# Two normalised depthwise convolutions: another place for conv 2's scale and shift in VectorE's order

### Which function is being tuned?

```python
def _gn(v, G=32, eps=1e-5):
    g = v.reshape(B_, G, C_ // G, H_, W_)
    m = jnp.mean(g, axis=(2, 3, 4), keepdims=True)
    s = jnp.var(g, axis=(2, 3, 4), keepdims=True)
    return ((g - m) / jnp.sqrt(s + eps)).reshape(v.shape)

x = x + conv(_gn(x), k)           # layer 1: depthwise 3x3, pad 1
w_sym = 0.25 * (w + rot90(w) + rot180(w) + rot270(w))
x = x + conv(_gn(x), w_sym)       # layer 2: depthwise 7x7, pad 3
```

### What was edited?

The call that computes conv 2's scale and shift, five VectorE instructions on 128x4 values once a unit, stands behind the addition of conv 2's result and ahead of the statistics of x. Before, it stood behind conv 1's eviction and the statistics.

```diff
                 if t <= NCH + 1:
                     add_conv2(t - 6, at)
+                n = t - 3
+                if real(n) and n % CPU_ == 0:
+                    scale_and_shift(1, n // CPU_)
 
                 n = t + 4
                 if real(n):
...
                     v.tensor_tensor(MQ1[:, :, 1], MQ1[:, :, 1], MSQ[:], ALU.add).then_inc(mq_ready, 1)
 
-                n = t - 3
-                if real(n) and n % CPU_ == 0:
-                    scale_and_shift(1, n // CPU_)
                 n = t - 4
                 if real(n):
                     dve.wait_ge(high_gathered[n % 2], ((at(n) - n % 2) // 2 + 1) * HIGH_LANDED)
```

### What does the profiler show before the change?

The page is one execution under the profiler, slowest core; times in us unless marked ns, Lnnn a source line. Parts: engine busy times, 40 slices in busy tenths (PEclk is TensorE's granted clock), DMA queues, the critical chain, the costliest instruction groups (busy, mean ns, idle before and its releaser), DMA issues.

```text
span 3070.6 us, 76368 instructions
## 1 busy us (share of the span) xinstructions
PE 2858.3 (93%) x28676; PEld 1824.7 (59%) x28676; DVE 2793.0 (91%) x5244; ACT 2166.6 (71%) x3969; POOL 2176.3 (71%) x2322
## 2 busy tenths in 40 slices
PE   4789999999999999999999999999999999999996
PEld 2456666666666656666666666666666656666663
DVE  6769999999999999999999999999999989999985
ACT  4757777777777777767777777777777767777771
POOL 5657677677677677777777767767777767777773
PEclk9889999999999999999999999999999999999997
DMA  8998988888888888888888888888888888888866
GB/s 240 235 246 241 239 239 231 237 236 235 238 234 236 231 223 236 239 228 233 240 235 236 238 233 237 233 232 238 235 237 228 241 224 236 231 235 234 238 166 177
DMA packets 966560, 712.44 MB, mean 232 GB/s; under 512 B 102958, under 2 KB 904750, under 8 KB 966126
## 3 DMA queue, kind: packets, MB, share of 16 engines
q1 hardware_dynamic: 511534, 383.52, 46.4%
q10 hardware_dynamic: 405504, 201.38, 22.5%
q0 software_dynamic: 49152, 122.65, 16.1%
HBM read 259.73 MB, written 220.81 MB: 156 GB/s over the span
## 4 chain that ended last, share of the span: by engine, by line
DVE 47%; PE 22%; POOL 13%; ACT 6%; DMA 5%; issue 4%; SPq 2%; ACTq 1%; DVEq 0%; POOLq 0%
PE PS L750 13%; POOL H L653 12%; DVE X L493 12%; DVE BN L485 9%; DVE X L457 9%; PE PS L783 8%; DVE BT L516 7%; DMA BT<-H 5%; DVE H L473 4%; ACT Z L546 4%; DVE MSQ L504 1%; DVE MQ L506 1%; SPq L246 1%; ACT H L563 1%; DVE TMP L428 1%
## 5 line engine op out<-in xcount | busy, mean ns | idle before, releaser
L750 PE MATMUL PS<-H,BAND 128*128 128x512 f16 x6912 | 1569.4, 386 | 19.6 <-POOL H L675 9.8
L750 PEld LDWEIGHTS PS<-H,BAND 128*128 128x128 f16 x6912 | 1018.6, 150 | 551.2 <-issue 106.4
L783 PE MATMUL PS<-BT,BAND 118*32 118x512 f16 x21504 | 1273.6, 393 | 54.1 <-DMA BT<-H 23.6
L675 POOL TENSOR_TENSOR H<-Z,H 128x512 f16<-128x512 f32 x768 | 833.0, 1095 | 360.6 <-ACT Z L566 356.2
L783 PEld LDWEIGHTS PS<-BT,BAND 118*32 118x32 f16 x21504 | 776.5, 132 | 500.7 <-issue 165.3
L653 POOL TENSOR_SCALAR H<-X,RB 128x512 f16<-128x512 f32 x768 | 915.8, 1201 | 219.0 <-DVE RB L447 197.4
L589 ACT ACTIVATE DUMP<-X 128x512 bf16<-128x512 f32 x768 | 475.9, 621 | 546.1 <-DVE X L493 434.3
L563 ACT ACTIVATE H<-X,RB 128x512 f16<-128x512 f32 x768 | 617.9, 805 | 78.3 <-DVE H L473 76.1
L566 ACT ACTIVATE Z<-X,RB 128x512 f32<-128x512 f32 x768 | 616.4, 803 | 0.0
L667 POOL DMA_DIRECT2D BT<-H x768 | 403.1, 530 | 286.7 <-PE PS L783 194.4
L516 DVE COPY BT<-BT 39x4256 f16<-39x4256 f16 x384 | 555.1, 1446 | 54.1 <-DMA BT<-H 42.7
(11 more groups left out here) (48 smaller groups left out, 367.6 us busy)
## 6 DMA issues: line engine op xcount, KB each, us to landing
X<-in_x SPq DMA_DIRECT2D x768, 256.0 KB, 4.5
out_y<-X ACTq DMA_DIRECT2D x768, 256.0 KB, 5.5
BT<-H POOLq DMA_DIRECT2D x384, 162.1 KB, 4.9
BT<-H POOLq DMA_DIRECT2D x384, 149.6 KB, 5.1
BT<-H SPq DMA_DIRECT2D x576, 99.8 KB
BT<-H SPq DMA_DIRECT2D x384, 62.3 KB
BT<-H SPq DMA_DIRECT2D x192, 83.1 KB
rows<-v_all SPq DMA_DIRECT2D x8, 1638.0 KB, 13.7
```

Of the source, the lines that this page charges most:

```text
L675: g.tensor_tensor(part(H1, n, 1, img, O1, P1), Z[:, img, :].rearrange("p (c w) -> p c w", c=CC), part(H1, n, 0, img, O1, P1), ALU.subtract ...
L750: last = mm(PA[:, ch, :], band[:, j, ws, :], data[:, :, O1 - 1 + j:O1 - 1 + j + W], start=k == 0, stop=k == 3 * K1 - 1)
L783: last = mm(banks2(n)[b * BL:(b + 1) * BL, ch, :], band[:, j, :], rows, start=j == 0, stop=j == K2 - 1, tile_position=(0, b * BL))
```

### How fast was the old version?

| what | value |
|---|---|
| median of three runs | 3067.88 us |
| the profiled execution: its own time | 3072.41 us |
| its span | 3070.6 us |
| mean granted TensorE clock | 0.973 of full speed |
| TensorE (PE) matmul busy | 2858.3 us, 93% |
| VectorE (DVE) busy | 2793.0 us, 91% |
| GpSimd (POOL) busy | 2176.3 us, 71% |
| ScalarE (ACT) busy | 2166.6 us, 71% |
| DMA moved | 712.44 MB, mean 232 GB/s |
| chain that ended last | DVE 47%, PE 22%, POOL 13%, ACT 6%, DMA 5% |

### What did the forecast say?

The prediction took VectorE's order, with its own waits between conv 2's scale and shift and the sums of x, to set the pace; 45 + 29 = 74 us saved gave 2994 us, range 2945 to 3055 us.

### What happened to the run time?

Change in run time: -4.2%.

The kernel takes 2942.48 us after the change (median of four runs, 2938.5 to 2943.82), against 3068.36 us before: a ratio of 0.9583, with a 95% interval from 0.9564 to 0.9601. That is 126 us less. The profiled execution has a span of 2940.9 us against 3070.6 us.

A forecast was written before the change was run, and what follows sets the result against it.

The forecast's parts named there:

- VectorE paces the kernel there, through TensorE's stall for the sums of x: Around the change VectorE's order sets the pace: TensorE stands still for its sums of x, 120.2 us, 1.9 us a unit.
- The scale comes about 5 us earlier, GpSimd starts about 3 us earlier: Conv 2's scale ready near 1534 instead of 1538.97 us; GpSimd, idle 3.09 us for it, starts its high parts 3.1 us earlier.
- The subtraction stops waiting for GpSimd: VectorE's subtraction of the low parts no longer waits for GpSimd: 67.2 us, 1.05 us a unit; two thirds counted, 45 us.
- The copies come nearer 2.56 us: VectorE's copies inside the block tile shorten from 3.46 us towards 2.56 us: up to 58 us, half counted, 29 us.
- Some comes back as waits for the gathers' DMAs: Part of VectorE's saving returns as DMA waits, 1.06 us already showing ahead of the copies; hence only 74 us counted.
- The later eviction is hidden: Conv 1's eviction on VectorE ends 1 us later, near 1539 us; TensorE wants its banks at 1540.59 us, so no cost.

### Why was the prediction wrong: the direction and the mechanism held, the size was held too low?

The forecast was 2994 us, with a range from 2945 to 3055 us; 2942.5 us was measured, 126 us gained where 74 were forecast. The step that failed is the cut of the sum from 125 us (67.2 us of the subtraction's waiting and up to 58 us of slower copies) to 74 us, for waits that were to come back, together with the missing term for the subtraction's own slower pace. The main cause of the gain is that GpSimd gets conv 2's scale earlier, so its high parts (L653) are through before VectorE's copies inside the block tile (L516) and subtraction of the low parts (L473) begin. With the change in place and GpSimd alone held back to its old moment, the kernel took 3083.3 us, 15 us more than before the change.

- **VectorE paces the kernel there, through TensorE's stall for the sums of x.** Right: the stall fell from 120.2 us to 38.6 us, and VectorE's share of the chain rose from 47% to 65%.
- **The scale comes about 5 us earlier, GpSimd starts about 3 us earlier.** Right: the scale was ready 5.1 us ahead of the copies in a unit after the change, and right at their start in one before it; the 197.4 us that GpSimd waited for the scale fell to 6.2 us, 3 us a unit.
- **The subtraction stops waiting for GpSimd: 67.2 us, two thirds of it counted, 45 us.** Too low. The wait went almost wholly (2.5 us is left). And the subtraction itself lost 33.6 us of busy time (523.9 to 490.3 us), for which there was no term; with GpSimd held back it took 522.2 us again. Idle and busy together, this group lost 64.6 + 33.6 = 98 us.
- **The copies come nearer 2.56 us: up to 0.9 us a unit, half of it counted, 29 us.** The busy time fell by 27.4 us, close to the count, but by luck: 3.46 us had been read from a unit whose copies began late, where 3.03 us is usual, and the usual 0.47 us went almost in full.
- **Some comes back as waits for the gathers' DMAs.** This is the step that failed: it was the reason for cutting the sum from 125 to 74 us, and nothing came back. The copies' idle time fell too, from 54.1 us to 30.9 us, and their wait for the DMA from 42.7 us to 19.3 us. That the uncut 125 us come so near the 126 us measured is luck: the 58 us in them for the copies are twice what the copies' busy time lost, and neither the subtraction's 33.6 us nor the dearer scale (below) is in them.
- **The later eviction is hidden.** It was, or nearly: TensorE waited 14.2 us for it ahead of conv 1, 9.7 us before. But two of the five moved instructions became dearer: L445 from 20.9 to 73.4 us and L441 from 20.9 to 29.9 us, 61.5 us that the prediction did not have. Against them the squares and sums of the statistics of x fell by 34 us (75.3 to 41.2 us), which was not in it either; that too belongs to GpSimd's earlier start, as with GpSimd held back they took 79.2 us.
- **TensorE's clock.** No term stood for it. With the stall of the kernel before filled with spare matmuls, the dips to half the clock went from 21 to 1 (between 300 and 2800 us) and the time fell by 13 us, net of what the spare matmuls cost. After the change there are 2 dips, so that much of the gain is the clock's, as far as the two can be told apart; by the units of the kernel before, which are 1.06 us longer at the median where they hold a dip, an estimate is 22 us for the 21.

These groups of VectorE, idle and busy together, come to -98 (subtraction), -51 (copies), -34 (squares and sums), +61.5 (scale): -121 us of the 130 us between the two spans.

Waiting and the slower pace of two engines beside each other were run apart only for the copies: two spare GpSimd instructions put beside them, with nobody waiting for their result, cost 27 us, of which the copies' own lengthening is 26.0 us. For the subtraction the 64.6 us of idle and the 33.6 us of busy time are read from the pages alone.

Not all of this overlap is gone. In another step of each unit GpSimd's high parts still run beside copies, after the change as before it: the four high parts took 5.03 us and the two copies 3.13 us in one unit after, 5.05 us and 3.14 us in one before.

The Trainium skill, in "SBUF — State Buffer", section "Who interferes with whom", says that a VectorE instruction with two SBUF inputs contends with a GpSimd instruction that reads SBUF, that one in a two-port mode contends with GpSimd as well, and that one with at most one SBUF input outside those modes does not. The traces agree for what reads two tensors or one from SBUF: GpSimd's four high parts took 6.57 us beside copies and the two-input subtraction, and 3.02 us beside the statistics, which read one tensor, and the eviction, which reads one of its two tensors from PSUM; the two-input L445 took 1.05 us beside a GpSimd subtraction and at most 0.166 us before the change. The copies, which have one input, were slowed as well (3.04 us instead of 2.56 us beside the two spare instructions); in which mode they run, no run here shows.

### What carries over to other kernels?

When one engine waits for a small result of another, ask not only how long it waits but beside what it will then run: an earlier start can move its work away from instructions that slow it and are slowed by it. Take the length of such an overlap from several units, and count busy time beside idle time. A saving on the engine that sets the pace should be cut only for a return whose size the rows give; two thirds and a half were round shares, with one wait of 1.06 us behind them.

### What did the runs show of the hardware?

- Four GpSimd instructions of 0.76 us each took 6.57 us beside VectorE's copies and subtraction, which themselves lengthened by 0.47 us (copies) and, waits included, 1.88 us (subtraction): in time of its own instructions the overlap cost GpSimd about 3.6 us, and VectorE about 1.1 us (0.47 us in the copies and 0.63 us in the subtraction).
- A VectorE instruction on 128x4 values, 0.16 us by itself, took 1.05 us when it met a GpSimd subtraction of 1.10 us. Where a small chain stands matters by what GpSimd does just then: 73.4 us against 21.7 us over the run for the same L445 in two places 2.5 us apart, while L441, two instructions ahead of it, went the other way, 29.9 us against 45.5 us.
- Of the 54 stalls of TensorE for the sums between 300 and 2800 us, 21, most of them of 1.95 us, were followed by a dip to half the clock (granted 0.5, 1.2 GHz); with 28 spare matmuls in the stall (1.74 us of work, 0.40 us of idle time left in one unit) there was one dip.
